# Transposing three and a half of four key tiles by DMA instead of on TensorE, in an adaLN attention and FFN block

## What was changed

Key tiles 0, 1 and 2 and the upper half of tile 3 are transposed by DMAs that SyncE issues, SBUF to SBUF; the lower half of tile 3 stays with TensorE and is copied out by ScalarE. The DMAs stand among the loads, so the masks and what follows them are issued later; the loads of the value bias and of the rank factors `c1` and `c2` move behind the load for CB. ScalarE takes over three of the four copies of transposed queries from VectorE, copies the third value tile and the fourth earlier, and weighs one block of SB behind each of the loop's steps 1 to 4. GpSimd adds the weighed blocks of SB, and repeats `c1`, after it has computed the first gate and multiplied `out_w` by it. TensorE's order and banks follow.

```diff
-        DVE_EARLY = (0, 5, QUADS - 1)
+        DVE_EARLY = (5, QUADS - 1)
...
-        UNIT_BANKS = [4, 6, 0, 1, 2, 0, 3, 1, 6]
+        UNIT_BANKS = [4, 6, 0, 1, 2, 4, 6, 3, 7]
...
-        BANKS_T = {"k0": [4, 5], "k1": [6, 7], "k2": [4, 5], "k3": [6, 7], "q": [4, 5]}
+        BANKS_T = {"k": 4, "q": [5, 6]}
...
             load_wm(STEPS[GA])
+            def transpose_keys(j, pairs=range(PAIRS)):
+                sp.wait_ge(s_kql, unit_of["k", j] + 1)
+                rows = kc[:, j, 2 * pairs.start:2 * pairs.stop, :, :].rearrange("p h s d -> p (h s d)")
+                return sp.dma_start_transpose(kt[:, pairs.start:pairs.stop, j * P:(j + 1) * P], rows)
+            sp.wait_ge(s_pads, 2)
+            transpose_keys(0).then_inc(s_kt, 16)
             for block in range(2):
                 for h in range(2):
                     rows = slice((2 * block + h) * OWN, (2 * block + h + 1) * OWN)
@@ -444,16 +454,12 @@
                     sp.dma_start(mask_late[rows, :], masks[late, 0:S]).then_inc(s_masks, 16)
                     sp.dma_start(mask_early[rows, :], masks[early, 0:S // 2]).then_inc(s_masks, 16)
             sp.dma_start(mask_k_raw[:, :], masks[:, S:S + 4 * OWN]).then_inc(s_masks, 16)
+            transpose_keys(1).then_inc(s_kt, 16)
+            transpose_keys(2).then_inc(s_kt, 16)
             load_wm(STEPS[SB])
-            sp.dma_start(v_bias[:, :], qkv_b[2 * E:3 * E].rearrange("(k p) -> p k", p=P),
-                         allow_slow_non_contiguous=True).then_inc(s_vbias, 16)
+            transpose_keys(3, range(PAIRS // 2, PAIRS)).then_inc(s_kt_late, 16)
             sp.dma_start(xo[:, :], x_own).then_inc(s_xo, 16)
             sp.dma_start(outb_sb[:, :], out_b.partition_broadcast(P)).then_inc(s_xo, 16)
-            sp.dma_start(c1_raw[:, :, :], c1.rearrange("(k p) n -> p k n", p=P)).then_inc(s_rank, 16)
-            sp.wait_ge(s_c2_clear, 1)
-            for strip in range(3):
-                sp.dma_start(c2_raw[strip * STRIP:strip * STRIP + RANK, :], c2t).then_inc(s_rank, 16)
...
             load_wm(STEPS[CB])
+            sp.dma_start(v_bias[:, :], qkv_b[2 * E:3 * E].rearrange("(k p) -> p k", p=P),
+                         allow_slow_non_contiguous=True).then_inc(s_vbias, 16)
+            sp.dma_start(c1_raw[:, :, :], c1.rearrange("(k p) n -> p k n", p=P)).then_inc(s_rank, 16)
+            sp.wait_ge(s_c2_clear, 1)
+            for strip in range(3):
+                sp.dma_start(c2_raw[strip * STRIP:strip * STRIP + RANK, :], c2t).then_inc(s_rank, 16)
             sp.wait_ge(s_pv, 2)
             load_wm(STEPS[GB])
...
             rope_add(4)
+            pool.wait_ge(s_kql, KQ_UNITS)
             for k in range(1, KB):
                 add_weighed(0, k)
@@ -573,17 +588,10 @@
             pool.tensor_copy(mask_k[:, :], mask_k_raw[:, :]).then_inc(s_casts, 1)
-            for k in range(1, KB):
-                add_weighed(1, k)
-            pool.wait_ge(s_rank, 16 * 4)
-            link(pool.memset(c1_rep[:, :, :, :], 0.0))
-            pool.tensor_copy(c1_rep[:, :, :, 0:RANK], c1_raw[:, :, :].unsqueeze(2).to_broadcast([P, KB, P // STRIP, RANK])
-                             ).then_inc(s_c1r, 1)
             pool.wait_ge(s_modout, DONE[GA])
-            pool.wait_ge(s_kt, 2 * TB)
+            pool.wait_ge(s_kt, 16 * (TB - 1))
+            pool.wait_ge(s_kt_late, 16)
             g = gate_bc[:, 0, :]
...
                 pool.tensor_tensor(ow[:, k, :], ow[:, k, :], gate_bc[:, 0, :], ALU.mult).then_inc(s_owg, 1)
+            for k in range(1, KB):
+                add_weighed(1, k)
+            pool.wait_ge(s_rank, 16 * 4)
+            link(pool.memset(c1_rep[:, :, :, :], 0.0))
+            pool.tensor_copy(c1_rep[:, :, :, 0:RANK], c1_raw[:, :, :].unsqueeze(2).to_broadcast([P, KB, P // STRIP, RANK])
+                             ).then_inc(s_c1r, 1)
...
-            def copy_keys(j, halves=range(2)):
-                for half in halves:
-                    act.wait_ge(s_kt, 2 * j + half + 1)
-                    pairs = slice(half * PAIRS // 2, (half + 1) * PAIRS // 2)
-                    act.activation(kt[:, pairs, j * P:(j + 1) * P],
-                                   ps16[BANKS_T[f"k{j}"][half]][:, :].rearrange("p (a s) -> p a s", s=P), ACT.Copy
-                                   ).then_inc(s_kc[half], 1)
             stack_high(0)
             stack_high(1)
             weigh(0)
             stack_high(2)
-            copy_keys(0)
-            stack_high(3)
-            copy_keys(1, range(1))
-            stack_high(4)
             def copy_values(j):
                 u = unit_of["v", j]
@@ -746,15 +749,25 @@
                 act.activation(v_sb[:, j, :, 0:D], ps[:, UNIT_BANKS[u], :].rearrange("p (h d) -> p h d", h=H), ACT.Copy
                                ).then_inc(s_vcp, 1)
-            copy_keys(2, range(1))
+            def copy_queries(n, hh):
+                act.wait_ge(s_qt, n + 1)
+                half = PAIRS // 2
+                part = slice(64 * hh, 64 * hh + 64)
+                act.activation(qt2[part, n * half:(n + 1) * half, :, hh, :],
+                               ps16[BANKS_T["q"][n]][part, :].rearrange("p (a u q) -> p a u q", a=half, u=TB), ACT.Copy
+                               ).then_inc(s_q1[n], 1)
             copy_values(0)
-            copy_keys(3, range(1))
-            copy_keys(1, range(1, 2))
-            copy_keys(2, range(1, 2))
+            stack_high(3)
             copy_values(1)
-            weigh(1, range(0, 2))
+            stack_high(4)
             copy_values(2)
-            copy_keys(3, range(1, 2))
+            act.wait_ge(s_k3, 1)
+            act.activation(kt[:, 0:PAIRS // 2, (TB - 1) * P:S], ps16[BANKS_T["k"]][:, :].rearrange("p (a s) -> p a s", s=P), ACT.Copy
+                           ).then_inc(s_k3c, 1)
+            copy_queries(0, 1)
+            copy_queries(1, 0)
+            copy_queries(1, 1)
...
                 if g == 0:
                     copy_max_rows(0)
-                    weigh(1, range(2, KB))
+                    copy_values(3)
                 if g == PART_QUADS[0].stop + 1:
                     copy_contexts(0)
                 if g == PART_QUADS[1].stop + 1:
                     copy_contexts(1)
                 exponentials(g, 0)
                 if g == 0:
-                    copy_values(3)
+                    exponentials(g, 1)
                 if g + 1 < QUADS - 1:
                     copy_max_rows(g + 1)
                 if g == 0:
                     act.wait_ge(s_modsum, DONE[GA])
                     act.activation(gate_bc[:, 0, :], ps[:, BANKS_MOD[STEPS[GA]], :], ACT.Copy).then_inc(s_modout, 1)
-                exponentials(g, 1)
+                else:
+                    exponentials(g, 1)
+                    if g <= KB:
+                        weigh(1, range(g - 1, g))
...
-            def copy_queries(n):
-                dve.wait_ge(s_qt, n + 1)
+            def copy_first_queries():
+                dve.wait_ge(s_qt, 1)
                 dve.wait_ge(s_qt2, 1)
-                half = PAIRS // 2
-                for hh in range(2):
-                    part = slice(64 * hh, 64 * hh + 64)
-                    dve.tensor_copy(qt2[part, n * half:(n + 1) * half, :, hh, :],
-                                    ps16[BANKS_T["q"][n]][part, :].rearrange("p (a u q) -> p a u q", a=half, u=TB)
-                                    ).then_inc(s_q1[n], 1)
-            copy_queries(0)
+                dve.tensor_copy(qt2[0:64, 0:PAIRS // 2, :, 0, :],
+                                ps16[BANKS_T["q"][0]][0:64, :].rearrange("p (a u q) -> p a u q", a=PAIRS // 2, u=TB)
+                                ).then_inc(s_q1[0], 1)
+            copy_first_queries()
...
-            def transpose_keys(j, halves=range(2)):
-                pe.wait_ge(s_kql, unit_of["k", j] + 1)
-                if j == 0:
-                    pe.wait_ge(s_pads, 2)
-                    pe.wait_ge(s_halves, 16)
-                for half in halves:
-                    if j >= 2:
-                        pe.wait_ge(s_kc[half], j - 1)
-                    elif half == 0:
-                        pe.wait_ge(s_rs, j + 1)
-                    for a in range(PAIRS // 2):
-                        p = half * PAIRS // 2 + a
-                        mm = pe.transpose(ps16[BANKS_T[f"k{j}"][half]][:, a * P:(a + 1) * P],
-                                          kc[:, j, 2 * p:2 * p + 2, :, :].rearrange("p h s d -> p (h s d)"), ident16)
-                    mm.then_inc(s_kt, 1)
+            def transpose_last_keys():
+                pe.wait_ge(s_kql, unit_of["k", TB - 1] + 1)
+                pe.wait_ge(s_halves, 16)
+                pe.wait_ge(s_vcp, 1)
+                for p in range(PAIRS // 2):
+                    mm = pe.transpose(ps16[BANKS_T["k"]][:, p * P:(p + 1) * P],
+                                      kc[:, TB - 1, 2 * p:2 * p + 2, :, :].rearrange("p h s d -> p (h s d)"), ident16)
+                mm.then_inc(s_k3, 1)
```

(57 more changed lines are left out.)

## The computation

```python
mod = (silu(c) @ wmod).reshape(2, 6, 1, 512)
sa, ca, ga, sb, cb, gb = (mod[:, i] for i in range(6))
ga, gb = (sign * max(|.|, 0.25) of each)
h = layernorm(x) * (1 + ca) + sa                  # x: 2 x 512 x 512
# attention: 32 heads of 16, rotary q and k, causal, softmax
x = x + ga * (softmax(mask(rope(q) @ rope(k).T / 4)) @ v @ out_w + out_b)
h = layernorm(x) * (1 + cb) + sb
# FFN, per row: in each block of 32 of the 1,792 units only the unit of the largest
# (h @ c1.T @ c2.T) is kept
x = x + gb * (relu(h @ w1.T) * kept @ w2t)
```

## Where the time went without the edit

| | before |
|---|---|
| time, median of 3 runs | 112.29 us (111.99 to 112.41) |
| profiled execution: time, span of its slowest core | 112.41 us, 110.5 us |
| TensorE busy (matmuls) | 105.6 us, 96% |
| VectorE, ScalarE, GpSimd busy | 76.0, 73.5, 66.2 us |
| ScalarE's copies of transposed keys (L729) | 7.9 us, 8 of 1034 ns; 3% of the chain of waits |
| L552, GpSimd's weighed sums | 7.1 us, 5 whose mean is 1429 ns in that group |
| first score by query; first score by key of the steady loop | 46.4 us; 54.8 us |
| from issue to landing: the load of `w1` piece 2 (L460, issued at 65.2 us) | 6.9 us |
| data moved | 22.61 MB, 205 GB/s over the span |

### One profiled run, no edit

The page is one execution under the profiler, slowest core; times in us unless marked ns, Lnnn a source line. Parts: engine busy times, 40 slices in busy tenths (PEclk is TensorE's granted clock), DMA queues, the critical chain, the costliest instruction groups (busy, mean ns, idle before and its releaser), DMA issues.

```text
span 110.5 us, 2352 instructions; the slowest of 8 cores (109.6 to 110.5 us)
## 1 busy us (share of the span) xinstructions
PE 105.6 (96%) x867; PEld 75.8 (69%) x867; DVE 76.0 (69%) x196; ACT 73.5 (66%) x126; POOL 66.2 (60%) x64
## 2 busy tenths in 40 slices
PE   6999999999999999999999999999999999999980
PEld 3344675868898887566566677886557667988980
DVE  2938527999979664599978894364573999973041
ACT  5925777593478799998798898997756952503000
POOL 7940078598599989644799999298309368000000
PEclk9999999999999999999999999999999999999998
DMA  3999999999999999999758475879900029980011
GB/s 74 185 281 290 292 345 315 301 277 295 240 253 304 190 259 342 376 295 303 263 166 281 133 259 147 245 211 311 279 3 0 0 38 173 205 154 0 6 47 47
DMA packets 14615, 22.61 MB, mean 205 GB/s; under 512 B 2118, under 2 KB 5446, under 8 KB 14604
## 3 DMA queue, kind: packets, MB, share of 16 engines
q1 hardware_dynamic: 13616, 20.63, 63.7%
q0 software_dynamic: 832, 1.69, 9.0%
q10 hardware_dynamic: 156, 0.14, 0.6%
HBM read 22.19 MB, written 0.26 MB: 203 GB/s over the span
## 4 chain that ended last, share of the span: by engine, by line
PE 65%; DVE 13%; POOL 10%; ACT 7%; issue 3%; DVEq 0%; ACTq 0%
PE ps L1298 10%; PE ps L1640 6%; POOL rot L543 6%; PE ps L1382 5%; PE ps L1450 5%; PE ps L1591 5%; PE ps L1416 4%; POOL wq_lo L537 4%; ACT kt L729 3%; PE ps L1484 3%; DVE h_lo L945 3%; DVE wq_lo L962 3%; PE ps L1196 3%; PE ps L1219 2%; PE ps L393 2%
## 5 line engine op out<-in xcount | busy, mean ns | idle before, releaser
L537 POOL TENSOR_TENSOR wq_lo<-wq_raw,wq_hi 128x512 fp32r<-128x512 f32 x9 | 13.3, 1495 | 8.6 <-ACT wq_hi L677 8.5
L393 PE MATMUL ps<-wq_hi,h_lo 128*128 128x512 f32 x36 | 15.6, 433 | 0.1
L395 PE MATMUL ps<-wq_hi,h_hi 128*128 128x512 f32 x36 | 14.2, 394 | 0.0
L394 PE MATMUL ps<-wq_lo,h_hi 128*128 128x512 f32 x36 | 14.1, 391 | 0.0
L1298 PE MATMUL ps<-twos 128*128 128x512 f32 (+2 forms) x22 | 11.3, 678 | 1.1 <-DVE twos L869 1.1
L772 ACT ACTIVATE probs<-ps 128x512 f32<-128x512 f32 (+1 forms) x16 | 10.9, 704 | 1.6 <-PE ps L1428 1.3
L624 POOL TENSOR_TENSOR w_lo<-w,w_hi_later 128x512 fp32r<-128x512 f32 (+1 forms) x8 | 7.8, 999 | 5.6 <-DVE h_lo L1104 4.6
L1022 DVE CUSTOM_DVE_ANT_0 masked<-ps,mask_late 128x512 bf16<-128x512 f32 x16 | 10.7, 688 | 0.6 <-PE ps L1382 0.5
L1382 PE MATMUL ps<-kt,qt 128*128 128x512 f16 (+1 forms) x32 | 10.0, 330 | 0.4 <-ACT v_sb L746 0.2
L1298 PEld LDWEIGHTS ps<-twos 128*128 128x128 f32 x22 | 5.0, 243 | 7.2 <-issue 6.2
L552 POOL TENSOR_TENSOR wm<-wm 128x512 f32<-128x512 f32 x5 | 7.1, 1429 | 3.8 <-ACT wm L672 3.5
(11 more groups left out here) (171 smaller groups left out, 266.6 us busy)
## 6 DMA issues: line engine op xcount, KB each, us to landing
wm<-in_wmod SPq DMA_DIRECT2D x4, 1024.0 KB, 10.0
w<-in_w1t SPq DMA_DIRECT2D x3, 1024.0 KB, 11.0
w<-in_w2t SPq DMA_DIRECT2D x3, 1024.0 KB, 8.4
wm<-in_wmod SPq DMA_DIRECT2D x4, 512.0 KB, 9.7
wq_raw<-in_qkv_w SPq DMA_DIRECT2D x2, 1024.0 KB, 11.6
xk<-in_x_keys SPq DMA_DIRECT2D x4, 256.0 KB, 5.8
wq_raw<-in_qkv_w SPq DMA_DIRECT2D x4, 256.0 KB, 9.2
ow<-in_out_w SPq DMA_DIRECT2D x1, 1024.0 KB, 13.1
```

The source lines that it names most:

```text
L393: eng.matmul(out_ap, l_lo, r_hi, start=k == 0, stop=False, skip_group_check=True)
L394: eng.matmul(out_ap, l_hi, r_lo, start=False, stop=False, skip_group_check=True)
L395: mm = eng.matmul(out_ap, l_hi, r_hi, start=False, stop=k == len(lhs) - 1, skip_group_check=True)
L537: pool.tensor_tensor(wq_lo[:, n, k, :], wq_raw[:, n, k, :], wq_hi[:, n, k, :].bitcast(F32), ALU.subtract).then_inc(s_wql_pool, 1)
```

## Expected

GpSimd's late sums would hold two loads, delaying ScalarE's second-norm logarithm from 78.4 to 84.5 us and the end by about 6 us, the 2 us won already included; 118.0 us, 80% between 114.3 and 121.0, against about 110.5 if nothing else moved.

## On the chip

The edit cost 15.1% of the run time.

The changed kernel took 129.22 us (median of five, 128.71 to 130.27) against 112.38 us before (111.99 to 112.64) on the same chip: 1.151 times, with a 95% interval of 1.148 to 1.154. The profiled execution took 130.27 us, the span of its slowest core is 128.4 us.

The account below looks back on a forecast made before the run.

Parts of the forecast that it names:

- the path of the loads: GpSimd's late sums hold SyncE's loads for GB and w1 piece 2, ScalarE waits, and the end moves about 6 us.
- The attention loop some 2 us earlier: Between 34 and 54 us, fewer TensorE transposes and ScalarE copies bring the first gate and the attention loop some 2 us earlier.
- The sums end at 71.5 us and hold two loads: GpSimd starts at 53, its sums end at 71.5; loads for GB and piece 2 go out near 72, not 60.1 and 65.2.
- Piece 2 of `w1` lands 9 us after its issue: Issued near 72, landed about 81: 6.9 us for one such load, plus 2 to 3.5 for the megabyte ahead.
- From the landing of piece 2 to the logarithm of the second norm 3.5 us: On ScalarE, four roundings (1.8 us) and c2 (1.8 us) come first; the logarithm starts near 84.5 instead of 78.4.
- TensorE has no gap that could take it up, and some clock may be lost: From the second norm's logarithm on, TensorE absorbs nothing, so the end moves about 6 us; clock loss in its wait unpriced.
- slow transposing transfers: If the transposing DMAs are slow, the attention scores start later still; no size given.

## Looking back

### Why the prediction was wrong

The direction and one path were foreseen, the size was not: 118.0 us was forecast, with 121 as the upper end, and 129.2 was measured. The step that failed is the path of the loads. The prediction let GpSimd's late sums delay two loads on a DMA that could otherwise keep up, and put the waits for stacked keys in SyncE's order, the transposes' own time there and the moved loads at nothing.

**The main cause.** The loads for the second half of the kernel arrive late (piece 2 of `w1` at 90.1 us instead of 72.1), so ScalarE, which waits for that one 16.7 us, reaches the second norm at 93.9 us instead of 78.4, and TensorE, which has to wait, runs part of what follows at half clock. Two parts of the change do this, each sufficient for much of it. GpSimd's late sums alone made the kernel take 1.133 times its time before; the held loads alone, with all transposes on TensorE, 1.072 times; both without transposes by DMA 1.119; the whole change 1.151. In the whole change the backlog of transfers is what binds: with the sums ended 7.8 us earlier the critical load went out only 0.6 us earlier and the lowest time was 128.9 us, and with that load issued early too the kernel still took 1.153 times.

Close behind lies the value bias, which the prediction did not mention. Its load, moved behind the one for CB, landed at 81.7 us, VectorE waited 11.3 us for it, and so the statistics of the second norm were ready at 91.1 us instead of 78.4. Had piece 2 been in time, the norm would have started at most 2.9 us earlier (an estimate from these two times). That load alone in its old place was not tried.

**The attention loop some 2 us earlier: wrong.** It ended at 71.1 us against 71.2 before. TensorE's and ScalarE's savings were real (matmuls fell by 56, seven copies of 1 us are gone), but the first score by query came at 47.2 us instead of 46.4, behind the copy of the last keys and the copies of queries that ScalarE had taken over. GpSimd's gate started at 56.1 us, not 53. Its row of sums was there at 54.6 us (55.2 before), so 0.6 us had been won; then it waited 1.4 us more for the transfer of the last half tile, which landed 9.7 us after its issue behind a megabyte of weights.

**The sums end at 71.5 us and hold two loads: right in kind, 5.2 us short.** The forecast was that GpSimd's gate, its multiplication of `out_w` and then the three sums end at 71.5 us, and that the loads for GB and for piece 2 wait for them. They ended at 76.7: the gate 3.1 later, 1.9 us of waiting for `out_w`, whose load took 17.1 us from issue to landing. That the same moment was also when SyncE had worked off its other loads (76.70 us) was not seen.

**Piece 2 of `w1` lands 9 us after its issue: 3.9 short.** It took 12.9 us. The estimate was 6.9 us, read from the kernel before, and at least 2 for the megabyte ahead. The 6.9 belonged to a load with nothing issued in the 5 us before it and the 4 us behind it; here GB was just ahead and two loads of `w2` followed within 5 us. In the five more kernels where it was issued behind a held or filled queue it took 11.5 to 15.1 us, and in the one where it went out alone at 65.0 us, 7.3. The 2 us for a megabyte were short too: they ask for 520 GB/s, and the fastest slice of the kernel before ran at 376.

**From the landing of piece 2 to the logarithm of the second norm 3.5 us: right,** it was 3.8. ScalarE waits for that load in program order ahead of the norm.

**TensorE has no gap that could take it up, and some clock may be lost: right, without a price.** From the logarithm to the end it was 32.1 us before and 34.5 after. TensorE did nearly nothing from 74 to 83 us, while the value bias was missing, and the granted clock fell in that gap and again after a shorter one at 92.4 to 94.1 us, in which TensorE waited for ScalarE (the changed kernel; columns: from:to, length, TensorE's busy time and its matmuls, granted clock, DMA share, GB/s):

```profile
74.00:77.00 3.00, 0.17 (x10) 1.00 0.97 294
77.00:80.00 3.00, 0.00 (x0) 0.63 0.91 158
80.00:83.00 3.00, 0.08 (x1) 0.50 1.03 329
...
90.00:94.00 4.00, 2.35 (x24) 1.00 0.77 293
...
96.00:98.00 2.00, 2.00 (x6) 0.50 0.34 47
```

0.50 is 1.2 GHz. The second fall is the one that the end of the kernel paid for. From the transposes of the second norm to the first three-pass product it was 5.0 us before (80.61 to 85.65) and 8.0 after (95.57 to 103.56); behind that, both kernels need 24.8 us to the end.

Together: 5.2 for the issue, 3.9 for the landing, 0.3 between, 2.4 behind, 11.8 us. The prediction's terms, with the logarithm at 84.5 us, lead to a span of 116.6 us (84.5 and the old 32.1 from there on), and the span was 128.4.

**The omission.** The prediction named slow transposing transfers only as a delay of the scores. It saw that SyncE's queue holds what stands behind a wait, used that for the load behind GB, and did not ask it of the waits for stacked keys. SyncE issued nothing from 18.3 to 33.0 us. From 18 to 29 us the DMA still ran at a share of 0.96, with most loads landing 9 to 14 us after their issue, and then it ran dry (0.04 from 29 to 33); before the change its share was 1.0 all the way to 54 us, so there was no reserve. The four transposes then kept SyncE another 9.0 us. Before the change 7.2 MB passed from 29 to 54 us; with the loads held 4.2 MB, and with the transposes too 3.4 MB, 1.8 of them transposed keys. At the 300 GB/s of the fuller stretches the missing 5.6 MB of loads are 19 us (an estimate). Idle time behind 54 us took up a part of it: the DMA's share was 0.63 from 54 to 66 us before and 0.94 after.

What the transposes by DMA cost alone, with the old order of the loads, was not tried, since they need a place in that order; nor was issuing them from ScalarE's queue.

### What to carry to other kernels

Before a wait goes into a queue of loads, count the bytes that stand behind it and whether the DMA has idle time to bring them in again: here 15 us without an issue, in a stretch where the DMA had run at a share of 1.0, could not be repaid before the loads were needed. When two parts of a change end in the same load, their prices neither add nor can be taken back one at a time: undo both, and look for the next load in line. A small load is no exception: the value bias, 2 KB, was moved behind megabytes and held VectorE 11.3 us. Price a landing by how many megabytes are issued around it, not by one that was issued alone.

### What the runs showed of the hardware

A transposing transfer of 128 x 2048 fp16, SBUF to SBUF, kept SyncE 2.2 to 2.8 us with its issue, and the first landed 4.4 us after its issue began, on an empty queue. From 42 to 45 us, when the masks had landed and the next load was not yet issued, so that two of these transfers were all that ran, the rates were 217, 174 and 139 GB/s at a share of the DMA of about 1 and more, where loads ran at 295 GB/s at that share before. In the changed kernel 7,296 more packets were under 512 bytes than before, about 2,080 for each of 3.5 tiles, so some 250 bytes a packet. The Trainium skill (DMA: Bandwidth & Descriptors, Latency and other measured facts) gives 261 GB/s for a DMA transpose with a non-contiguous middle dimension. These three microseconds stayed below it, with transfers of 0.5 MB each.

The loads behind them landed late even when they had been issued: `out_w` 17.1 us after its issue, against 13.1 before. The same page of the Trainium skill (DMA: Bandwidth & Descriptors, Queues, rings and completion order) says that each DMA engine takes descriptors in the order of the ring. The landings in the changed kernel agree: the loads issued at 67.8 us (value bias), 76.8 (GB) and 77.2 (piece 2) landed at 81.7, 85.6 and 90.1.

Issuing itself took longer where more was under way: one load of 0.5 MB of `w1` kept SyncE 6.5 us at 56.7 us in the changed kernel, with the DMA at a share of 0.94 in that stretch, where the load of piece 2, 1 MB, kept it 0.37 us at 65.2 us before, at a share of 0.57 in that microsecond. With GpSimd's sums moved early in the changed kernel, it was this issuing that set when the critical load went out.
